# A quantised FFN pass whose x is normalised ahead of it by ScalarE, with the layer 1 loads in three groups

## The diff under test

The normalised x is now written in place of x for the seven other batches in layer 0, by ScalarE with a shift from VectorE (for the own batch it goes to a free buffer, and x and its mean and 1/std are kept); the peak is one maximum of absolute values over it. In the quantised pass GpSimd alone scales x and adds the rounding constant, and normalises the own batch's x in two steps after the turns of batches 3 and 4. VectorE clips and subtracts. GpSimd multiplies tiles 0, 2 and 4, VectorE 1, 3 and 5. The loads of layer 1 are issued in the order: three tensors for the first projections, three for the later ones, the reordering of the own rows, and then the rest; TensorE waits for each of the first two groups by itself. Declarations of tiles and semaphores are left out below.

```diff
--- before.py
+++ after.py
@@ -48,13 +48,11 @@
 FR = [min(P, F - P * i) for i in range(FT)]
 QMAX = 127.0
 
-POOL_TILES = (0, 1, 3, 4)
+POOL_TILES = (0, 2, 4)
 DVE_TILES = tuple(i for i in range(FT) if i not in POOL_TILES)
 GATES = 3
 
 PRODUCTS = 3
-
-POOL_ROWS = 2
 
 SCALE_AFTER = 1
 ROUND_AHEAD = 1
@@ -88,7 +86,7 @@
 
 BLOCK = 16
 OWN_WEIGHTS = ("d_wo", "d_wq", "d_wk", "d_wv", "r_wk", "r_wv", "r_wq")
-OWN_LOADS = 16 * (len(OWN_WEIGHTS) + 10)
+MIX_LOADS, CTX_LOADS, OWN_LOADS = 16 * 3, 16 * 3, 16 * 11
 PAIR = 2
 
 
...
@@ -344,6 +344,10 @@
         def residual(b):
 
             return own_x[:, :, :] if b == OWN else x[:, b * TT:(b + 1) * TT, :]
+
+        def normal(b):
+
+            return xin[:, OWN % XIN_RING, :, :] if b == OWN else residual(b)
 
         def weight_steps(n):
 
@@ -417,6 +421,8 @@
 
                 if n == 0 and b:
                     pool.wait_ge(xh_done.sem, xh_done.at(b - 1, 1))
+                if n == 1 and b:
+                    pool.wait_ge(renorm_done.sem, renorm_done.at(b - 1, 1))
                 root_steps(pool, mv[:, n], var_eps[:, n], rstd[:, n], half, b, aggr, eps_done, rstd_done, pool_passed)
 
             def end_keys(b):
@@ -555,6 +561,14 @@
                 act.wait_ge(fft_done.sem, fft_done.at(b, 1))
                 act.activation(tr[:, :], KV[:, :], ACT.Copy).then_inc(tr_copied.sem, 1)
 
+            def renormalise(b):
+
+                act.wait_ge(shift2_done.sem, shift2_done.at(b, 1))
+                for t in range(TT):
+                    last = act.activation(normal(b)[:, t, :], residual(b)[:, t, :], ACT.Identity, bias=shift2[:, t:t + 1],
+                                          scale=rstd[:, 1, t:t + 1])
+                last.then_inc(renorm_done.sem, 1)
+
             def copy_weight(n):
 
                 act.wait_ge(w_turned.sem, n + 1)
@@ -598,11 +612,15 @@
                 if b:
                     copy_transform(b - 1)
                 cross(b, 1)
+                if b >= 2:
+                    renormalise(b - 2)
                 if b + 1 < B:
                     last_weights(b + 1)
             copy_weight(2)
             copy_z(B - 1)
             copy_transform(B - 1)
+            renormalise(B - 2)
+            renormalise(B - 1)
 
         @block.tensor
         def _(pe):
@@ -990,29 +1008,25 @@
 
                 dve.wait_ge(ext_done.sem, ext_done.at(b, 2))
                 moments(b, 1, bn2, aggr2)
-                dve.tensor_reduce(ext[:, 0, :], residual(b), AX.X, ALU.max)
-                dve.tensor_reduce(ext[:, 1, :], residual(b), AX.X, ALU.min).then_inc(ext_done.sem, 1)
-
-            def next_peak(b):
-
-                mr = own_mr[:, :, :] if b == OWN else mean_rstd[:, at(b * TT, TT), :]
-                copies = mr.shape[2] // 2
-                dve.wait_ge(ext_done.sem, ext_done.at(b, 3))
+
+            def next_shift(b):
+
                 dve.wait_ge(rstd2_done.sem, rstd2_done.at(b, 1))
                 dve.wait_ge(aggr2.sem, aggr2.at(b, TT))
-                for i in range(2):
-                    last = dve.tensor_tensor(ext[:, i, :], ext[:, i, :], mv[:, 1, :, 0], ALU.subtract)
-                last.then_inc(ext_done.sem, 1)
-                dve.wait_ge(ext_done.sem, ext_done.at(b, 4))
-                dve.scalar_tensor_tensor(ext2[:, :], ext[:, 1, :], -1.0, ext[:, 0, :], ALU.mult, ALU.max).then_inc(ext_done.sem, 1)
-                dve.wait_ge(ext_done.sem, ext_done.at(b, 5))
-                dve.tensor_tensor(ext2[:, :], ext2[:, :], rstd[:, 1, :], ALU.mult).then_inc(ext_done.sem, 1)
-                dve.wait_ge(ext_done.sem, ext_done.at(b, 6))
-                dve.tensor_reduce(ext[:, 0, 0:1], ext2[:, :], AX.X, ALU.max).then_inc(ext_done.sem, 1)
-                dve.wait_ge(ext_done.sem, ext_done.at(b, 7))
-                dve.tensor_tensor(peak[:, 0:1], peak[:, 0:1], ext[:, 0, 0:1], ALU.max)
-                dve.tensor_copy(mr[:, :, 0::2], mv[:, 1, :, 0:1].broadcast_to([P, TT, copies]))
-                dve.tensor_copy(mr[:, :, 1::2], rstd[:, 1, :].unsqueeze(2).broadcast_to([P, TT, copies])).then_inc(kept.sem, 1)
+                if b:
+                    dve.wait_ge(renorm_done.sem, renorm_done.at(b - 1, 1))
+                dve.scalar_tensor_tensor(shift2[:, :], mv[:, 1, :, 0], -1.0, rstd[:, 1, :], ALU.mult, ALU.mult).then_inc(shift2_done.sem, 1)
+                if b == OWN:
+                    dve.tensor_copy(own_mr[:, :, 0::2], mv[:, 1, :, 0:1].broadcast_to([P, TT, 2]))
+                    dve.tensor_copy(own_mr[:, :, 1::2], rstd[:, 1, :].unsqueeze(2).broadcast_to([P, TT, 2]))
+
+            def next_peak(b):
+
+                dve.wait_ge(renorm_done.sem, renorm_done.at(b, 1))
+                dve.tensor_reduce(ext[:, :], normal(b).rearrange("p t n -> p (t n)"), AX.X, ALU.max, apply_absolute_value=True)\
+                   .then_inc(extreme.sem, 1)
+                dve.wait_ge(extreme.sem, extreme.at(b, 1))
+                dve.tensor_tensor(peak[:, 0:1], peak[:, 0:1], ext[:, :], ALU.max).then_inc(kept.sem, 1)
                 dve.wait_ge(kept.sem, kept.at(b, 1))
 
             def quantise_weight(n):
@@ -1097,6 +1111,8 @@
                 if b >= 2:
                     next_moments(b - 2)
                 turn_n(b, 1)
+                if b >= 3:
+                    next_peak(b - 3)
                 divide(b, 0)
                 turn_o(b, 0)
                 if b + 3 < B:
@@ -1107,7 +1123,7 @@
                 if more:
                     maxima(b + 1, 0, (0, 1, 2))
                 if b >= 2:
-                    next_peak(b - 2)
+                    next_shift(b - 2)
                 if more:
                     maxima(b + 1, 0, (3,))
                 if more:
@@ -1122,9 +1138,12 @@
             fold(B - 1)
             add_transform(B - 2)
             next_moments(B - 2)
+            next_peak(B - 3)
+            next_shift(B - 2)
+            add_transform(B - 1)
             next_peak(B - 2)
-            add_transform(B - 1)
             next_moments(B - 1)
+            next_shift(B - 1)
             next_peak(B - 1)
 
 
...
@@ -1331,23 +1350,30 @@
 
             @block.sync
             def _(sp):
-                reorder_own(sp, g, own_written, own_read, lambda: load_own(sp, ins, g))
+                load_mix(sp, ins, g)
+                reorder_own(sp, g, own_written, own_read)
+                load_own(sp, ins, g)
 
             @block.gpsimd
             def _(pool):
                 def scale_x(b, first=False):
 
-
                     if not first:
                         pool.wait_ge(rounded.sem, rounded.at(b - 1, 2))
                     if b == OWN:
-                        pool.wait_ge(own_rq.sem, 1)
-                    rows, tiles = xs[:, 0:POOL_ROWS, :], at(b * TT, POOL_ROWS)
-                    pool.tensor_tensor(rows, x[:, tiles, :], mean_rstd[:, tiles, 0].unsqueeze(2).broadcast_to([P, POOL_ROWS, D]),
-                                       ALU.subtract).then_inc(scaled.sem, 1)
-                    pool.wait_ge(scaled.sem, scaled.at(b, 1))
-                    pool.tensor_tensor(rows, rows, rq[:, tiles].unsqueeze(2).broadcast_to([P, POOL_ROWS, D]), ALU.mult)\
-                        .then_inc(scaled.sem, 1)
+                        pool.wait_ge(own_normal.sem, 2)
+                    src = own_n[:, :, :] if b == OWN else x[:, at(b * TT, TT), :]
+                    pool.tensor_scalar(xs[:, :, :], src, level[:, 0, 1:2], ROUND, ALU.mult, ALU.add).then_inc(scaled.sem, 1)
+
+                def normalise_own(i):
+
+                    mr = mean_rstd[:, own_tiles, i].unsqueeze(2).broadcast_to([P, TT, D])
+                    if i:
+                        pool.wait_ge(own_normal.sem, 1)
+                        pool.tensor_tensor(own_n[:, :, :], own_n[:, :, :], mr, ALU.mult).then_inc(own_normal.sem, 1)
+                    else:
+                        pool.wait_ge(own_read.sem, 16 * 2)
+                        pool.tensor_tensor(own_n[:, :, :], x[:, own_tiles, :], mr, ALU.subtract).then_inc(own_normal.sem, 1)
 
                 def multiply(b, n, first=False):
 
@@ -1364,6 +1390,8 @@
                         multiply(b, n, first)
                         if n == SCALE_AFTER and b + 2 < B:
                             scale_x(b + 2)
+                    if OWN - 4 <= b < OWN - 2:
+                        normalise_own(b - OWN + 4)
 
                 pool.memset(h[FR[-1]:P, FT - 1, :], 0.0).then_inc(h_padded.sem, 1)
                 pool.wait_ge(h_padded.sem, 1)
@@ -1380,26 +1408,21 @@
 
                     if b:
                         dve.wait_ge(rounded.sem, rounded.at(b - 1, 2))
-                    if b == OWN:
-                        dve.wait_ge(own_rq.sem, 1)
-                    for t in range(POOL_ROWS, TT):
-                        n = b * TT + t
-                        dve.tensor_scalar(xs[:, t, :], x[:, n, :], mean_rstd[:, n, 0:1], rq[:, n:n + 1], ALU.subtract, ALU.mult)\
-                           .then_inc(dve_scaled.sem, 1)
```

(59 more changed lines are left out.)

## What the kernel has to compute

```python
x = x + _L0_attn_ref(_layernorm(x), ...)      # attention over compressed keys, then a real 2-D FFT
x = x + _L0_xattn_ref(_layernorm(x), ctx_1024, ...)
x = x + _L0_ffn_ref(_layernorm(x), ...)
x = x + _L1_attn_ref(_layernorm(x), ...)
x = x + _L1_xattn_ref(_layernorm(x), ctx_1024, ctx_1024, ...)
x = x + _L1_ffn_ref(_layernorm(x), ...)

def _act_fake_quant(x, clip_factor):           # of _L0_ffn_ref
    scale = sigmoid(clip_factor) * max(abs(x)) / 127      # the maximum is over all batches
    return clip(round(x / scale), -128, 127) * scale
# _L0_ffn_ref
xq = _act_fake_quant(x, clip_x[0])
gate = einsum('bsh,ih->bsi', xq, _weight_fake_quant(w_gate))   # 256 -> 704
up = einsum('bsh,ih->bsi', xq, _weight_fake_quant(w_up))
h = _act_fake_quant(silu(gate) * up, clip_down[0])
return einsum('bsi,hi->bsh', h, _weight_fake_quant(w_down))
```

## The kernel as it stood

| | us |
|---|---|
| median of 3 executions (lowest) | 679.37 (677.89) |
| the profiled execution's own time | 679.08 |
| its span, slowest core (all: 672.5 to 677.4) | 677.4 |
| layer 0 up to the last instruction of its peak (from the span's start) | 393.9 |
| first matmul of the quantised pass | 405.3 |
| start of the xqt copy of each batch | 404.2, 412.6, 420.6, 437.1, 445.6, 454.2, 463.5, 473.7 |
| last hmax of the quantised pass | 487.0 |
| busy of the span: PE, DVE, ACT, POOL | 79%, 71%, 36%, 36% |
| busy of 200 to 250 us: PE, DVE, ACT, POOL | 47.4, 41.5, 24.5, 25.6 of 50 |
| busy of 440 to 470 us: PE, DVE, ACT, POOL | 27.2, 27.1, 24.8, 23.6 of 30 |
| GpSimd in the pass: tensor_tensor 128x512 on h and on xs | 1.29 and 1.04 each |

### Its profile

The page is one execution under the profiler, slowest core; times in us unless marked ns, Lnnn a source line. Parts: engine busy times, 40 slices in busy tenths (PEclk is TensorE's granted clock), DMA queues, the critical chain, the costliest instruction groups (busy, mean ns, idle before and its releaser), DMA issues. The chain is left out here.

```text
span 677.4 us, 9471 instructions; the slowest of 8 cores (672.5 to 677.4 us)
## 1 busy us (share of the span) xinstructions
PE 532.5 (79%) x3512; PEld 292.4 (43%) x3512; DVE 481.2 (71%) x961; ACT 241.2 (36%) x387; POOL 243.4 (36%) x230
## 2 busy tenths in 40 slices
PE   4597989888969989999968428597568789963895
PEld 4343445453634536464615313343233244532563
DVE  2503857679596895969698966599675989965682
ACT  0112343526125351534434018588530066202121
POOL 0200231707118071534446237477220044431241
PEclk9787898999879998999969559799859899978798
DMA  7621020201202010010100019310000000000000
GB/s 209 195 61 33 2 72 2 94 1 52 86 1 93 1 63 1 1 63 1 64 0 1 0 33 297 95 32 0 2 0 0 1 2 1 1 1 0 0 0 32
DMA packets 16003, 27.04 MB, mean 40 GB/s; under 512 B 3877, under 2 KB 9934, under 8 KB 15830
## 3 DMA queue, kind: packets, MB, share of 16 engines
q1 hardware_dynamic: 15958, 26.45, 12.4%
HBM read 25.38 MB, written 1.33 MB: 39 GB/s over the span
## 5 line engine op out<-in xcount | busy, mean ns | idle before, releaser
L444 POOL TENSOR_SCALAR_AFFINE_SELECT pt<-pt 128x1024 f32<-128x1024 f32 x64 | 70.8, 1127 | 164.7 <-ACT pt L528 164.5
L895 DVE TENSOR_REDUCE top<-psum 128x8 f32<-128x264 f32 (+1 forms) x64 | 50.3, 827 | 45.3 <-PE psum L658 45.2
L528 ACT ACTIVATE pt<-psum 128x1024 f32<-128x1024 f32 x64 | 62.1, 1022 | 56.7 <-PE psum L685 56.7
L621 PE MATMUL psum<-wckv,xt 128*128 128x512 f32 x128 | 69.1, 679 | 0.8 <-ACT xt L500 0.8
L621 PEld LDWEIGHTS psum<-wckv,xt 128*128 128x128 f32 x128 | 38.1, 314 | 21.6 <-issue 12.6
L1359 POOL TENSOR_TENSOR h<-up,gate 128x512 f32<-128x512 f32 x32 | 40.8, 1293 | 17.8 <-ACT up L1524 12.2
L707 PE MATMUL psum<-pt,v 128*32 128x512 f32 x256 | 36.7, 646 | 12.5 <-POOL pt L444 9.6
L683 PE MATMUL psum<-qt,kpad 32*128 32x512 f32 x256 | 39.2, 684 | 2.3 <-ACT pt L528 2.3
L1518 ACT ACTIVATE gate<-psum,sw 128x512 f32<-128x512 f32 (+1 forms) x48 | 33.1, 691 | 17.8 <-PE psum L1481 13.2
L653 PE MATMUL psum<-kpad,qt 32*128 32x258 f32 (+3 forms) x512 | 30.3, 351 | 8.8 <-DVE top L895 2.9
L925 DVE STREAM_TRANSPOSE nt<-psum 128x512 f32<-128x512 f32 x32 | 22.6, 706 | 17.0 <-PE psum L707 16.8
(11 more groups left out here) (352 smaller groups left out, 1129.2 us busy)
## 6 DMA issues: line engine op xcount, KB each, us to landing
xin<-in_x SPq DMA_DIRECT2D x8, 512.0 KB, 6.7
ctx_t<-in_ctx_t SPq DMA_DIRECT2D x8, 512.0 KB, 5.5
xres<-in_x_mirrored SPq DMA_DIRECT2D x8, 512.0 KB, 4.8
rot<-in_rot SPq DMA_DIRECT2D x1, 1024.0 KB, 11.4
raw_weight<-in_l0f_down SPq DMA_DIRECT2D x1, 704.0 KB, 8.0
f_raw<-in_l1f_down SPq DMA_DIRECT2D x1, 704.0 KB, 9.9
raw_weight<-in_l0f_gate SPq DMA_DIRECT2D x1, 640.0 KB, 4.3
raw_weight<-in_l0f_up SPq DMA_DIRECT2D x1, 640.0 KB, 4.4
```

Source lines behind the costliest of these rows:

```text
L444: pool.affine_select(out=p, in_=p, pattern=[[0, 2], [1, S]], compare_op=ALU.is_ge, fill=0.0, base=1, channel_multiplier=-CF).then_inc(mask ...
L528: act.activation(pt[:, n % 2, 2 * i:2 * i + 2, :], quad[:, 2 * i:2 * i + 2, :], ACT.Exp, scale=D ** -0.5)\
L621: last = pe.matmul(KV[:, :], xt[:, k, i:i + CF * (NC - 1) + 1:CF], wckv[:, i, k, :], start=i == 0 and k == 0, stop=i == CF - 1 and k == KT ...
L895: last = dve.tensor_reduce(top[:, t, :, 2 * f:2 * f + 2], quad[:, :, OFF[t]:OFF[t] + 2 * nk].rearrange("p r (e k) -> p r e k", e=2), AX.X, ...
```

## Measured

Run time went down by 0.7%.

The changed kernel takes 676.15 us (median of 19 executions, 673.58 at the lowest), 0.993 of the kernel before (95% interval 0.9902 to 0.9957). It is a little faster, by about 4.8 us by that ratio, where 10.9 were forecast. Timed again it was at 0.9955 (0.9935 to 0.9974), 675.27 us, or 3.1 us faster.

What follows compares the result with a forecast made beforehand. TensorE was taken as 95% busy in layer 0's loop and held by waits for loads and xq in the pass. 679.4 - 7.5 - 3.5 - 2 - 1 + 3.5 = 668.9 us; predicted 668.5, between 661.5 and 675.5 eight times in ten.

Steps and rivals of the forecast that it cites:

- The loads of layer 1: Quantised pass, third turn: TensorE's 6.16 us wait for the loads goes and its projection gets shorter; 7.5 us less.
- The last three turns: End of the quantised pass: the wait of up to 2.21 us for xq and the slow clock after it go; 3.5 us less.
- The first two turns and the start: Start of the quantised pass and its first two turns: 2 us less; VectorE has about 1 us less in a turn.
- Inside the loop of layer 0: VectorE gets some 2 us back per batch, TensorE is 95% busy, ScalarE's four instructions fall into idle time; 1 us less.
- The end of layer 0: Own batch's peak must wait for root, shift, 2.06 us on ScalarE and 1.19 on VectorE; 3.5 us more.
- The last turn of layer 0: Layer 0's last turn: the sum had no term for the bias and transform additions running at the same time.
- The way to a slower kernel: ScalarE's 2.06 us show in five batches, the pass gives back only 6.16: 687 us; slower by over 2%: 0.03.

## Review

### Why the prediction was wrong

The forecast was 668.5 us, between 661.5 and 675.5; measured were 676.15, and 675.27 when it was timed again. The main cause of the missing time is a collision on layer 0's last turn that the sum did not have: GpSimd's two additions of the bias run beside VectorE's additions of the transform, the first two of which then take 2.37 and 2.56 us where one takes 0.41 alone. All eight take 8.6 us in place of 2.75, and TensorE waits 8.53 us for the transpose behind them. With that bias held back until VectorE is done, the stretch from the last turn's start to the quantised pass's first copy falls from 70.0 to 64.6 us and the kernel to 670.06 us. The first two turns of the pass give 2.0 us of this back on the median core (8.7 and 10.5 us in place of 7.7 and 9.5), so that 3.4 are left there; two or three cores of the changed kernel, which were 3.5 us slower than the others and set its time, gain 6.9.

- **The loads of layer 1 (forecast 7.5 us less): right, a little too large.** The third turn of the pass, in which TensorE had waited for the loads, went from 16.4 to 8.5 us. With the loads alone in three groups the kernel took 671.57 us, 0.9912 of the kernel before, or 6 us less: the turn fell by 7.3 us, and the two behind it grew by 0.5 each.
- **The last three turns (3.5 us less): right.** The turns of 9.3 and 10.2 us and the last stretch of 13.4 became 8.8, 8.5 and 12.0, together 3.6 us. TensorE's wait for the rounded x (xq) is gone, and the clock stays up: granted were 0.99 in the last stretch, 0.87 before.
- **The first two turns and the start (2 us less): the step that failed in the pass.** The two turns took 16.4 us before and 17.2 after, 19.2 on the three slower cores; the start, from the peak to the first copy, gave 1.2 us (10.5 to 9.3). Together that is 0.4 us less on the median core and 1.6 more on the slower ones. The forecast added up VectorE's work (1 us less in a turn) and did not ask in which order it comes, nor what it now runs beside. It took each of the two scalings that go at 0.84 to 0.94 us, though two of them took 0.85 together where GpSimd did not hold them up; part of the rest is not saved but comes back in the first step of the rounding, whose mean went from 0.69 to 1.12 us. The new tiles put the product of tile 1, which frees a bank of PSUM for TensorE, behind the rounding of the next batch, and there it is held up by GpSimd's products: 1.16 and 1.64 us for two instructions that take 0.69 each alone. TensorE waits 2.97 us. With the old tiles and everything else of the change the second turn takes 7.7 us on all cores instead of 9.5 to 10.5, although the rounding is held up just as long.
- **Inside the loop of layer 0 (1 us less): right in its direction, too small.** From the start of the second turn to that of the last it is 230.5 us against 232.7.
- **The end of layer 0 (3.5 us more): right in size, in part by luck.** From the end of the own batch's transform to the last step of the peak it was 5.15 us and is 8.52, or 3.4 more. But the chain that the forecast named (root, shift, ScalarE's 2.06 us, one reduction) costs only 2.0 of it, 5.3 us against 3.3 from the moments to the peak, because two reductions and six small steps go; with the own batch's peak as before it is 3.3 us again, and the stretch up to the pass 1.9 us shorter. The other 1.4 us come from a reduction that the forecast did not name: that of the seventh batch's peak, 1.20 us, now stands between the own batch's transform and its moments.
- **The last turn of layer 0 (nothing): this is the step that made the result.** The forecast looked at what the change adds to each engine, and took it that work whose instructions stay the same also stays the same length. The bias and the transform are untouched by the change. They collide because TensorE's granted clock is 1.00 at the start of that turn where it was 0.50: its scores take 1.14 us instead of 2.09, and GpSimd gets to the bias 9.0 us into the turn instead of 12.4, while VectorE, held up by GpSimd's masks, starts its additions at 9.4 instead of 7.8. The collision follows the clock and not the new code, as one core of either layer 0 shows. In the kernel with the loads alone, whose layer 0 is the old one, the clock on core 0 was at 1.00 there, the additions took 2.37 us beside the bias, TensorE waited the same 8.53 us, and that core needed 68.6 us up to the pass where the other seven needed 62.8 to 63.4. In the kernel with both edits, core 7 had 0.53 with the new layer 0: its additions started at 7.8 us and took 0.41 each, and the bias had to be held back for 0.31 us only.

Over the cores of all profiled executions those scores ran at the full clock on 1 of 16 with the old layer 0, and on 47 of 48 with the new one. The new layer 0 brings the full clock about, then; by which of its parts is not shown. The way to a slower kernel that was named, ScalarE's normalising in front of the next batch's scores, did not come: no turn of the loop from the third on is longer than before on the median core, and the two ahead of the last take 34.8 us against 34.9.

With both losses taken away, the bias held back and the product's tiles shared out as before, the kernel took 666.69 us, 0.9819 of the kernel before and 8.6 us under the changed kernel timed beside it. The two edits account for what was missing against the forecast of 668.5, and 1.8 us more. On the median core the stretch up to the pass and the pass itself give 6.0 us of this; set against the two slow cores of the changed kernel it is 9.5.

The slowing of one engine by the other fits the Trainium skill, "SBUF — State Buffer", section "Who interferes with whom": VectorE and GpSimd share a pair of ports, and a VectorE instruction with two inputs in SBUF blocks against a GpSimd instruction that reads SBUF, for whole instructions; a reduction doesn't. This case's traces agree: 0.41 us against 2.37 to 2.56 for the additions, and 1.19 us for a tensor_reduce that ran during GpSimd's bias of 2.35 us, against 1.20 us for one with GpSimd idle.

### What to carry to other kernels

When a change frees time on one engine, look not only at what waits for it but at which pairs of instructions on VectorE and GpSimd will now run at the same time: a pair that just misses today is a cost of whole instructions tomorrow, and one wait that keeps them apart can be worth as much as the change (here 3 to 6 us, by the ratios or the times, where the whole change gave 3 to 5). When work moves between engines, ask of each instruction that frees a buffer what stands in front of it in its new queue, not only how full the queue is. And look behind a stretch that became shorter: with the bias held back, and again with the own batch's peak as before, about 2 us were gone again two turns later.

### What the runs showed of the hardware

A core on which TensorE had the full clock was slower for it: in the kernel with the loads alone, core 0 came to its last turn of layer 0 at 335.1 us, the others at 338.8 to 342.3, but it needed 68.6 us from there to the pass where they needed 62.8 to 63.4, and so it lost at least 5.2 us of its lead. And VectorE's additions were stretched to about the length of the GpSimd instruction beside them (2.37 and 2.56 us beside 2.51 and 2.41, and 1.26 beside a mask of 1.2), so in these rows the price of an overlap follows from the other engine's instruction, not from one's own 0.41 us.
